# Router and experts in one block, with rows chosen for the first half of the sequences first

### Which function is being tuned?

```
h = tokens(x); h += attn0(norm(h)); h += ffn0(norm(h)); h += attn1(norm(h)); h += ffn1(norm(h))

def ffn1(x):                                   # x: 16 sequences of 128 tokens, 256 features; 16 experts
    p = softmax((silu(x @ router_w1) @ router_w2).transpose(0, 2, 1), over the 128 tokens)
    weight, index = top_k(p, 64)               # for each sequence and expert
    weight = weight / (weight.sum(-1) + 1e-9)
    xe = x[index]
    y = (silu(xe @ w1[e]) * (xe @ w2[e])) @ w3[e] * weight
    return zeros.at[index].add(y)
```

### What was edited?

The router becomes a class whose parts run on each engine ahead of the experts, in the experts' block; its PSUM banks are those of the experts, and its large tiles lie where the experts' tiles lie later. Logits, choice and slots are done for the first eight sequences first, each step waiting for the one before it; parts of the second half's softmax stand between the rounds. The gather of expert 0's tile 0 waits for the first four slot writes only. The second half is chosen after that; the two splits of tile 0 stand behind its sixth and seventh rounds, and its slots are turned on TensorE behind the first gate and value matmuls. Tile 1 of expert 0 is gathered after the second half's slots, and turned later within tile 0 than before. The store of h to the output is issued after the stores of the normalised rows. The diff, cut:

```diff
+class Router:
...
+        self.p_r1, self.p_logit, self.p_rows, self.p_slot = banks[2:5], banks[5], banks[6], banks[7]
+        self.norm = Norm(sp, c, h, stats.mv, None, None, False, banks[0:2] + banks[6:8], whole=True, room=room)
+        self.x_hi, self.x_lo = room.sb("x_hi", [P, K, T], F32R), room.sb("x_lo", [P, K, T], F32R)
+        self.norm.x_hi, self.norm.x_lo, self.act1 = self.x_hi, self.x_lo, room.sb("act1", [P, T])
...
+    def gpsimd(self, pool):
+        for odd in range(2):
+            pool.iota(self.base[CAP * odd:CAP * odd + CAP, :], pattern=[[2 * P, S // 2]], base=odd * P,
+                      channel_multiplier=0, allow_small_or_imprecise_dtypes=True).then_inc(self.base_ok, 1)
+        pool.wait_ge(self.base_ok, 2)
+        pool.wait_ge(self.r1_hi_ok, 1)
+        pool.tensor_tensor(self.r1_lo[:], self.r1[:], self.r1_hi[:].bitcast(F32), ALU.subtract)\
+            .then_inc(self.r1_lo_ok, 1)
+        for i in range(3):
+            self.weights.cut_lo(pool, 0, 0, i)
...
+        weights.load3(sync, weights.w3_d[0])
+        for i in range(CH):
+            sync.wait_ge(norm.xn_ok, 4 * i + 4)
+            sync.dma_start(self.xn_d[4 * i:4 * i + 4].rearrange("s b f -> b s f"), norm.xn[:, 4 * i:4 * i + 4, :])\
+                .then_inc(self.xn_stored, 16)
+        sync.dma_start(self.out.rearrange("s b f -> b s f"), self.h[:]).then_inc(self.h_stored, 16)
...
+        def logits(i):
+            pe.wait_ge(self.act1_ok, i + 1)
+            for s in range(4 * i, 4 * i + 4):
+                mm = pe.matmul(self.p_logit[:, s * E1:(s + 1) * E1], self.act1[:, s * P:(s + 1) * P], self.r2[:],
+                               start=True, stop=True)
+            if i % 2:
+                mm.then_inc(self.logits_made, 1)
+
+        def turn_rows(i):
+            pe.wait_ge(self.logits_ok, i + 1)
+            if i == 0:
+                pe.wait_ge(self.norm.lo_ok, S)
+            pe.transpose(self.p_rows[:, i * P:(i + 1) * P], self.logit[i][:], self.c["ident"][:])\
+                .then_inc(self.rows_made, 1)
+
+        def beside(s):
+            i, q = (s - 6) // 4, (s - 6) % 4
+            if s >= 6 and q < 3:
+                hidden(i, q)
+            if s == 13:
+                logits(0)
+
+        self.norm.tensor(pe, beside)
+        logits(1)
+        hidden(2, 2)
+        turn_rows(0)
+        for q in range(3):
+            hidden(3, q)
+        for i in range(2, CH):
+            logits(i)
+        turn_rows(1)
+        self.turn_slots(pe, 0)
+
+    def turn_slots(self, pe, i):
+        pe.wait_ge(self.twice_ok, 2 * i + 2)
+        for a in range(2):
+            n = 2 * i + a
+            mm = pe.transpose(self.p_slot[:, n * P:(n + 1) * P], self.twice[i][:, a, :, :]
+                              .rearrange("p r c -> p (r c)"), self.c["ident"][:])
+        mm.then_inc(self.slots_made, 1)
...
+        self.norm.scalar(act, beside)
+        for i in range(2):
+            self.weights.cut_hi(act, 0, 0, i)
+        exp(0)
+        for i in range(2, CH):
+            silu(i)
+        self.weights.cut_hi(act, 0, 0, 2)
+        exp(1)
+
+    def copy_logits(self, dve, i):
+        dve.wait_ge(self.logits_made, i + 1)
+        dve.tensor_copy(self.logit[i][:], self.p_logit[:, i * P:(i + 1) * P]).then_inc(self.logits_ok, 1)
+
+    def shift(self, dve, i):
+        rows = self.p_rows[:, i * P:(i + 1) * P]
+        dve.wait_ge(self.rows_made, i + 1)
+        self.chain(dve.tensor_reduce(self.row[i][:], rows, axis=X, op=ALU.max))
+        dve.tensor_scalar(self.prob[i][:], rows, self.row[i][:], None, ALU.subtract).then_inc(self.shifted, 1)
+
+    def normalise(self, dve, i):
+        chain, prob, row = self.chain, self.prob[i], self.row[i]
+        dve.wait_ge(self.exped, i + 1)
+        chain(dve.tensor_reduce(row[:], prob[:], axis=X, op=ALU.add))
+        chain(dve.reciprocal(row[:], row[:]))
+        chain(dve.tensor_scalar(prob[:], prob[:], row[:], None, ALU.mult))
+
+    def pick(self, dve, i, between):
+        chain, prob, row, best, best_i = self.chain, self.prob[i], self.row[i], self.best[i], self.best_i[i]
+        for r in range(CAP // 8):
+            cols = slice(8 * r, 8 * r + 8)
+            chain(dve.max(best[:, cols], prob[:]))
+            chain(dve.max_index(best_i[:, cols], best[:, cols], prob[:]))
+            chain(dve.match_replace(prob[:], best[:, cols], prob[:], -1.0))
+            if r in between:
+                between[r]()
+        chain(dve.tensor_reduce(row[:], best[:], axis=X, op=ALU.add))
+        chain(dve.tensor_scalar_add(row[:], row[:], 1e-9))
+        chain(dve.reciprocal(row[:], row[:]))
+        chain(dve.tensor_scalar(best[:], best[:], row[:], None, ALU.mult))
+        both = [P, 2, CAP]
+        dve.tensor_copy(self.twice[i][:, 0], best[:].unsqueeze(1).to_broadcast(both)).then_inc(self.twice_ok, 1)
+        dve.tensor_copy(self.twice[i][:, 1], best_i[:].unsqueeze(1).to_broadcast(both)).then_inc(self.twice_ok, 1)
+
+    def vector(self, dve, cut_first):
+        self.norm.vector(dve)
+        self.chain = Chain(dve, self.steps)
+        self.copy_logits(dve, 0)
+        self.shift(dve, 0)
+        self.normalise(dve, 0)
+        self.pick(dve, 0, {3: lambda: self.copy_logits(dve, 1), 4: lambda: self.shift(dve, 1),
+                           6: lambda: self.normalise(dve, 1)})
+        self.slots(dve, 0)
+        self.pick(dve, 1, {5: lambda: cut_first(0), 6: lambda: cut_first(1)})
+
+    def slots(self, dve, i):
+        four = slice(4 * i, 4 * i + 4)
+        dve.wait_ge(self.slots_made, i + 1)
+        dve.wait_ge(self.base_ok, 2)
+        for odd in range(2):
+            rows = slice(CAP * odd, CAP * odd + CAP)
+            src = self.p_slot[rows, 2 * i * P:2 * (i + 1) * P].rearrange("p (a b odd e) -> p a b odd e", a=2, odd=2, e=E1)
+            dve.tensor_copy(self.slot_w[rows, four, :], src[:, 0, :, odd, :]).then_inc(self.slots_ok, 1)
+            dve.tensor_tensor(self.slot_i[rows, four, :], src[:, 1, :, odd, :],
+                              self.base[rows, four].unsqueeze(2).to_broadcast([CAP, 4, E1]), ALU.add)\
+                .then_inc(self.slots_ok, 1)
...
-        build_router(nc, c, h, stats, xn_d, out, slot_i, slot_w, weights, r1_d, r2_d)
+        p_gate = [keep.ps(f"p_gate{i}", [P, BANK]) for i in range(2)]
+        p_value = [keep.ps(f"p_value{i}", [P, BANK]) for i in range(2)]
+        p_y = [keep.ps(f"p_y{i}", [P, BANK]) for i in range(HALF - 1)]
+        p_turn = keep.ps("p_turn", [P, BANK])
+        with ExitStack() as early:
+            router = Router(Space(nc, outer, "router"), Space(nc, early, "router"), c, h, stats, xn_d, out, slot_i, slot_w,
+                            weights, r1_d, r2_d, p_gate + p_value + [p_turn] + p_y)
...
+        def first(e, cc):
+
+            return isinstance(e, int) and e == 0 and cc == 0
...
+            router.sync(sync)
...
+            router.gpsimd(pool)
+            pool.wait_ge(router.xn_stored, 16 * CH)
+            pool.wait_ge(router.logits_made, router.HALVES)
             for cc in range(2):
+                pool.wait_ge(router.slots_ok, 4 * cc + 4)
                 gather(0, cc)
+            pool.wait_ge(router.h_stored, 16)
...
-                        if cc == 0 and f % 2:
+                        if first(e, cc):
+                            if f == 0:
+                                router.turn_slots(pe, 1)
+                            if f == 3:
+                                turn(e, 1, 0)
+                        elif cc == 0 and f % 2:
                             turn(e, 1, f // 2)
                         elif more and f % 2:
                             turn(e + 1, 0, f // 2)
+                    if first(e, cc):
+                        pe.wait_ge(router.slots_ok, 4 * router.HALVES)
                     wait(pe, y_ok, 4 * n)
                     pe.wait_ge(hid_lo_ok, 4 * n + 3)
                     for q in range(HALF - 1):
                         reduce(par, q, (0, 1, 2), False)
+                    if first(e, cc):
+                        turn(e, 1, 1)
                     pe.wait_ge(hid_lo_ok, 4 * n + 4)
                     for q in range(HALF - 1):
                         reduce(par, q, (3,), True).then_inc(y_made, 1)
                     pe.wait_ge(y_ok, 4 * n + 1)
                     reduce(par, HALF - 1, (0, 1, 2, 3), True).then_inc(y_made, 1)
 
+            router.tensor(pe)
+            pe.wait_ge(router.act1_ok, CH)
             turn(0, 0, 0)
...
-                        if f == 1:
+                        if f == 1 and not first(e, cc):
...
-                    copy_next(e, more, cc, 1)
+                    copy_next(e, more, cc, 0 if first(e, cc) else 1)
+                    if first(e, cc):
+                        copy_next(e, more, cc, 1)
...
+            router.scalar(act)
             copy_xe(0, 0, 0)
...
-                        if f == 1:
+                        if f == 1 and not first(e, cc):
...
+                    if first(e, cc):
```

(99 more changed lines are left out.)

### What does the profiler show before the change?

One profiled execution on the slowest core, in us unless ns is written; L12 is line 12 of the kernel. 1 busy time (PEld: TensorE's weight loads), 2 busy tenths in 40 slices (PEclk: granted clock), 3 DMA queues, 4 the chain that ended last, 5 costly groups with the idle time before them and its releaser, 6 DMA issues. The chain is left out here.

```text
span 1504.2 us, 26258 instructions
## 1 busy us (share of the span) xinstructions
PE 1346.7 (90%) x9072; PEld 1167.4 (78%) x9072; DVE 919.0 (61%) x1961; ACT 637.4 (42%) x1171; POOL 506.6 (34%) x439
## 2 busy tenths in 40 slices
PE   6899999999697994489999855999999999999996
PEld 4589999998686774378887834888888888888885
DVE  3647878788886555757777764444454444444542
ACT  2335444444234442224445342454554454445542
POOL 6310000000023663400000023566666655666653
PEclk9799999999857998599999976999999999999998
DMA  2300000000042224200000042445555444455432
GB/s 58 94 8 15 9 15 8 0 0 2 25 172 92 85 85 147 73 15 2 1 2 2 1 158 84 98 100 105 120 108 111 111 102 98 98 102 101 102 56 29
DMA packets 51991, 97.45 MB, mean 65 GB/s; under 512 B 9217, under 2 KB 36354, under 8 KB 49474
## 3 DMA queue, kind: packets, MB, share of 16 engines
q0 software_dynamic: 29600, 45.91, 15.9%
q1 hardware_dynamic: 22306, 50.42, 10.5%
HBM read 68.12 MB, written 28.18 MB: 64 GB/s over the span
## 5 line engine op out<-in xcount | busy, mean ns | idle before, releaser
L1928 POOL DMA_INDIRECT out<-f_y,f_slot_i x128 | 211.5, 1652 | 197.1 <-ACT f_y L2030 170.3
L1919 POOL DMA_INDIRECT f_rows<-xn_rows,f_slot_i x128 | 137.4, 1074 | 53.6 <-issue 35.0
L2069 DVE TENSOR_TENSOR f_hid<-f_p_value,f_silu 128x512 f32<-128x512 f32 x128 | 88.3, 690 | 106.0 <-PE f_p_value L71 106.0
L71 PE MATMUL f_p_y<-f_w_hi,f_hid_hi 128*128 128x256 f32 x512 | 149.5, 292 | 0.0
L2021 ACT CAST f_hid_hi<-f_hid 128x512 fp32r<-128x512 f32 x128 | 79.5, 621 | 154.3 <-DVE f_hid L2069 154.3
L71 PE MATMUL f_p_y<-f_w_lo,f_hid_hi 128*128 128x256 f32 x512 | 143.4, 280 | 0.0
L71 PE MATMUL f_p_y<-f_w_hi,f_hid_lo 128*128 128x256 f32 x512 | 143.3, 280 | 0.0
L2074 DVE TENSOR_TENSOR f_hid_lo<-f_hid,f_hid_hi 128x512 fp32r<-128x512 f32 x128 | 88.8, 694 | 69.3 <-ACT f_hid_hi L2021 66.5
L866 POOL MEMSET f_tri_f<- 128x128 f32 x1 | 0.2, 205 | 329.6 <-POOLq L119 329.6
L71 PEld LDWEIGHTS f_p_y<-f_w_hi,f_hid_hi 128*128 128x128 f32 x512 | 96.2, 188 | 4.2 <-ACT f_y L2030 1.4
L71 PEld LDWEIGHTS f_p_y<-f_w_hi,f_hid_lo 128*128 128x128 f32 x512 | 97.5, 191 | 0.0
(11 more groups left out here) (378 smaller groups left out, 4025.8 us busy)
## 6 DMA issues: line engine op xcount, KB each, us to landing
f_w<-in_f_w SPq DMA_DIRECT2D x16, 1024.0 KB, 5.4
f_w<-in_f_w SPq DMA_DIRECT2D x16, 512.0 KB, 5.5
f_w_raw<-in_f_w SPq DMA_DIRECT2D x9, 512.0 KB, 5.3
a_w_raw<-in_a_w SPq DMA_DIRECT2D x8, 256.0 KB, 2.6
xn_rows<-f0a_ln_xn SPq DMA_DIRECT2D x4, 512.0 KB, 6.6
f_x_hi<-y_rows SPq DMA_DIRECT2D x8, 256.0 KB, 5.5
f_x_lo<-y_rows SPq DMA_DIRECT2D x8, 256.0 KB, 6.1
out<-all_h SPq DMA_DIRECT2D x1, 2048.0 KB, 12.5
```

The costliest lines, as they stand in the source:

```text
L71: mm = pe.matmul(out, lhs, rhs, start=first and n == 0, stop=last and n == len(pairs) - 1)
L1919: pool.indirect_dma_start(out=rows[cc][:, q, :], out_offset=None, in_=rows_d, in_offset=slots(e, HALF * cc + q)).then_inc(rows_in[cc], 16)
L1928: pool.indirect_dma_start(out=out_rows, out_offset=slots(e, b), in_=y[cc][:, q, :], in_offset=None, compute_op=ALU.add).then_inc(added[b], 16)
L2069: dve.tensor_tensor(hid[f % 2][:], p_value[f % 2][:], silu[f % 2][:], ALU.mult)\
```

### How long did it take before?

| what | value |
|---|---|
| median of 3 runs (lowest to highest) | 1507.23 us (1503.16 to 1507.51) |
| profiled execution, its time | 1505.91 us |
| profiled execution, its span | 1504.2 us |
| TensorE busy in the span | 1346.7 us (90%) |
| VectorE busy | 919.0 us (61%) |
| ScalarE busy | 637.4 us (42%) |
| GpSimd busy | 506.6 us (34%) |
| mean granted clock of TensorE, share of full speed | 0.938 |

### What was expected?

Bound: a chain of single steps, VectorE alone until the first gather, TensorE from the first gate matmul. That matmul 6.0 us earlier (916.6, was 922.61), less 0.7 for the first tile, gives 5.3 us: 1501.9 us, 8 in 10 between 1498 and 1506.

### Did it help?

Run time stayed within half a per cent, up by 0.38%.

The changed kernel takes 1511.44 us (median of 7 runs, 1509.98 to 1513.16) against 1506.31 us for the kernel before, timed beside it. The ratio is 1.0038, with a 95% interval of 1.0028 to 1.0048: some 5 us slower, where 5 us faster was forecast. The profiled execution took 1509.98 us, with a mean granted clock of 0.942 (0.938 before).

What follows compares the result with a forecast made beforehand.

Steps and rivals of the forecast that it cites:

- router's start to the first round: Router, first half: first round at about 890.6 us, held by the exponential behind two weight splits and a ScalarE table load.
- one round of one half: Choice in the router on VectorE: 1.05 us a round for one half alone, against 1.44 us for both halves together.
- eight rounds with the steps between: Router's choice: 8.4 us of rounds plus about 1.9 us for the second half's softmax steps between, ending at 900.9.
- end of the rounds to the first gather: Router's end: about 4 us instead of 5.4, the barrier of over 1 us gone; gather starts near 904.9, not 911.98.
- first gather to the rows: Tile 0's gather: its rows land 7.2 us after it started, at 912.1.
- rows to the first gate matmul: Tile 0: 3.4 us plus 1.05 for a second-half round between the two splits; gate at 916.6, 6.0 us earlier.
- loss in the first tile: Experts' first tile: 0.7 us taken off the gain, as VectorE and the late second gather may hold it up.
- The step that failed: First gate matmul: each microsecond earlier is one off the end, if the first tile runs no worse; 6.0 us earlier.
- The strongest way to the other side: Second half's slots wait behind slow-clock gate and value matmuls; tile 1's gather late, TensorE stalls some 8 us: about 1509 us.

### Why was the prediction wrong?

**What the change did in the router was forecast well.** Forecast was a first gate matmul 6.0 us earlier and 5.3 us in all. Counted from the router's first instruction (868.90 us after, 870.33 before), the gate starts 5.4 us earlier and tile 1 5.0 us earlier. In five more profiles of the changed kernel, with unused bytes in other places but the same router, tile 1 starts 66.2 to 67.0 us after the router's first instruction (67.7 in the changed kernel, 72.7 before), so the gain repeats. Term by term:

| term | forecast | measured after |
|---|---|---|
| router's start to the first round | 20.3 us | 21.7 us (868.90 to 890.56) |
| one round of one half | 1.05 us | 1.11 us (890.56 to 891.67) |
| eight rounds with the steps between | 10.3 us | 10.5 us (890.56 to 901.10) |
| end of the rounds to the first gather | about 4 us | 3.8 us (to 904.88) |
| first gather to the rows | 7.2 us | 6.6 us (to 911.52) |
| rows to the first gate matmul | 4.45 us | 4.3 us (to 915.79) |
| loss in the first tile | 0.7 us | 0.4 us |

The one term that is clearly off, 1.4 us late, is a single instruction (the other terms together came out some 0.8 us shorter, so the gate lies 0.6 us behind the forecast): the 128x128 TENSOR_SCALAR that divides the first half's probabilities took 1.73 us, and the same for the second half 0.28 us. During the first GpSimd was splitting weights (888.10 to 890.45 us), and the VectorE instruction ended at 890.52, right behind it; the five profiles with unused bytes show the same 1.73 us. This is what the Trainium skill says (SBUF — State Buffer, Who interferes with whom): a `tensor_scalar` in a mode that uses both of VectorE's port pairs shares one of them with GpSimd, and the later one waits for the whole instruction of the other. This trace agrees with it: 1.45 us more, and an end 0.07 us behind GpSimd's; which mode the instruction ran in, no run shows.

**The step that failed** was the sentence that a microsecond by which the first gate matmul starts earlier is a microsecond of the end "if the first tile then runs no worse". The condition was laid on the first tile alone. The first tile ran as hoped; the 30 tiles of 512 rows behind it, whose instructions the diff does not touch, ran at 18.04 us instead of 17.70 (541.2 us against 531.1). The 5.0 us gained ahead of them and the 10.1 us lost in them are the measured 5 us of loss.

**The main cause is where the change put the experts' tiles.** The diff keeps the router's small tiles alive beside the experts', one of them 32 bytes wide, and every large tile of the experts behind it starts 32 bytes past a multiple of 64, where it started on one before. This is shown both ways. With 32 unused bytes allocated ahead of those tiles, and nothing else, the changed kernel fell from 1511.44 to 1502.43 us (from 5.1 us above the kernel before to 2.6 us below it: ratio 0.9986, 0.9976 to 0.9995; a tile 17.79 us). With the same 32 bytes in the kernel before, that one rose from 1505.04 to 1514.57 us (1.0061, 1.0044 to 1.0078; a tile 17.97 us). So the place carries most of the 0.34 us lost per tile; whether the merged block or the order of the work costs the 0.06 to 0.08 us that did not come back, no run shows.

**How far "a multiple of 64" carries.** Three placements of the experts' tiles on one (the kernel before, and the changed kernel with 32 or with 96 unused bytes) gave 17.70, 17.79 and 17.77 us a tile; three placements 32 bytes past one (the changed kernel, the changed kernel with 64 unused bytes, the kernel before with 32) gave 18.04, 17.88 and 17.97. The two groups do not overlap, but the gap between them (17.79 to 17.88) is smaller than the spread within the second: 64 unused bytes alone, which leave the remainder as it was, moved the pace by 0.16 us a tile, 5 us of the kernel (1511.44 to 1506.23 us). So the place is shown to set the pace; the multiple of 64 is a reading that fits these six placements, and no run tests it beyond them.

Nor does the start of a matmul's own operand tell its pace. With 32 unused bytes, which put all large tiles, the gathered rows xe among them, back on multiples of 64, six gate matmuls stayed at 1.40 us, and the whole gain lay in the output matmuls (5.70 instead of 5.92 us for 48). With 96 bytes the gain lay in the gate and value matmuls. With only hid_hi (the stationary operand of the output matmuls) and what lies behind it on multiples of 64 a tile took 17.92 us. With only xe (the moving operand of gate and value) and what lies between it and hid_hi on them it took 17.89 us, but that run also moved hid_hi by 64 bytes, and moving all tiles by 64 bytes gave 17.88 us with xe off. What property of the place sets the pace stays open, as does whether TensorE's own operands or other tiles that were shifted with them carry it.

**The engines that read and write the same tiles did not slow down.** From the page of the changed kernel (mean ns behind the busy us):

```profile
L2109 DVE TENSOR_TENSOR f_hid<-f_p_value,f_silu 128x512 f32<-128x512 f32 x128 | 88.3, 690 | 107.2 <-PE f_p_value L71 107.2
...
L2058 ACT CAST f_hid_hi<-f_hid 128x512 fp32r<-128x512 f32 x128 | 79.4, 620 | 158.4 <-DVE f_hid L2109 158.4
```

Before, the same two took 690 and 621 ns. It is the matmuls alone, 1.40 us for six instead of 1.37, 5.92 for 48 instead of 5.80, with the granted clock at 1.00 in both. The Trainium skill (SBUF — State Buffer, Operand start alignment) gives a rule for where an operand may start and says that it is "about legality, not speed". The runs here show that, among starts it allows, the place has a price in speed.

**The strongest way to the other side did not happen.** The prediction's way to a loss was that tile 1's rows come too late and TensorE stands for some 8 us. The gather did start late, at 922.13 us, behind the second half's slots, but TensorE waited only 0.26 us for it (the turning at 929.65 us). The 1509 us given for it is near the measured time by chance.

**What the change is worth.** With the large tiles back on multiples of 64 it is a gain of 2.6 to 2.9 us (1502.43 against 1505.04 us with 32 unused bytes, 1502.49 against 1505.40 with 96). That is less than the 5 us of the router because a tile still takes 0.06 to 0.08 us more than in the kernel before, which over 30 tiles is 2 to 2.5 us; whether the place or the merged block costs this rest, no run shows.

### What carries over to other kernels?

When a change keeps, adds or resizes any SBUF tile, compare the start addresses of the tiles behind it, and try padding odd little tiles (here 32 bytes) to 64 bytes, and in more than one place: here 32, 64 and 96 unused bytes gave 17.79, 17.88 and 17.77 us a tile, against 18.04 without. Where a stage that was not changed runs at another pace, put the spacing of its matmuls before and after side by side before looking for waits, and move the tiles by 32 bytes in both kernels: two cheap runs tell the place from the change. A gain of a few microseconds on the path ahead of a long matmul loop is small against 0.3 us in each of that loop's 30 turns.

### What did the runs show of the hardware that was not expected?

- The pace of a gapless stream of fp32r matmuls at the same granted clock depends on where its tiles lie: 17.70 to 18.04 us for the same tile of work, by shifts of 32 to 96 bytes. On average over 960 to 1460 us six gate matmuls took about 1.37 us in two of the eight kernels profiled (the kernel before, and the changed kernel with 96 unused bytes) and 1.40 to 1.41 us in the other six, 48 output matmuls 5.70 to 5.94 us, and the two did not go together (1.40 and 5.70 us with 32 unused bytes, 1.37 and 5.92 us with 96).
- A VectorE TENSOR_SCALAR of 0.28 us took 1.73 us beside a GpSimd TENSOR_TENSOR and ended 0.07 us behind it.
